# Writing out TensorE's loop over pairs of head groups in an attention stage

## The edit

The outer loop on TensorE over pairs 1 to 3 becomes a Python loop, so that the code of all pairs stands in the program one after the other. The pair's number, from which the values of the waits are made, is then a constant. The inner loop of seven turns, the order of the instructions and the programs of the other engines stay.

```diff
                 for gp in range(2):
                     group(0, gp)
-                with pe.Fori(1, groups // 2) as pair:
+                for pair in range(1, groups // 2):
                     for gp in range(2):
                         group(pair, gp)
```

## The program it belongs to

```python
scores = jnp.einsum('bhqd,bhkd->bhqk', q / math.sqrt(HEAD_DIM), k)
scores = scores + attention_bias            # (2, 16, 2048, 2048) f32
scores = jnp.where(src_mask, -jnp.inf, scores.astype(jnp.float32))
probs = jax.nn.softmax(scores, axis=-1).astype(v.dtype)
ctx = jnp.einsum('bhqk,bhkd->bhqd', probs, v)
```

## Where the time went without the edit

| what | value |
|---|---|
| median of 3 runs | 4188.16 us |
| the profiled execution's own time | 4188.23 us |
| its span in the profile | 4186.1 us |
| TensorE matmul busy | 4016.1 us (96%) |
| VectorE busy | 2815.3 us (67%) |
| ScalarE busy | 2380.0 us (57%) |
| GpSimd busy | 2378.8 us (57%) |
| mean granted TensorE clock | 0.98 |
| DMA | 871.70 MB, mean 208 GB/s |
| instruction queues (q8, q14) | 130 and 107 packets, 2.13 and 0.88 MB |

### Profiler output for the unedited kernel

One profiled execution on the slowest core, in us unless ns is written; L12 is line 12 of the kernel. 1 busy time (PEld: TensorE's weight loads), 2 busy tenths in 40 slices (PEclk: granted clock), 3 DMA queues, 4 the chain that ended last, 5 costly groups with the idle time before them and its releaser, 6 DMA issues. The chain is left out here.

```text
span 4186.1 us, 88822 instructions
## 1 busy us (share of the span) xinstructions
PE 4016.1 (96%) x35668; PEld 3255.8 (78%) x35732; DVE 2815.3 (67%) x3671; ACT 2380.0 (57%) x3406; POOL 2378.8 (57%) x987
## 2 busy tenths in 40 slices
PE   6996999999999999999999988999999999999967
PEld 4885888888888788887888877888888888888853
DVE  5664888888888888888888864444344344554436
ACT  3554888888888888887888843223233211311113
POOL 1114999999999899999999702222222011121106
PEclk9997999999999999999999999999999999999988
DMA  5888999999999899998998682001001200210032
GB/s 210 296 285 301 331 345 335 331 339 338 337 334 347 299 339 337 332 347 300 340 334 318 227 275 81 21 27 35 21 21 57 73 21 21 101 38 31 11 115 81
DMA packets 296529, 871.70 MB, mean 208 GB/s; under 512 B 37668, under 2 KB 120612, under 8 KB 227684
## 3 DMA queue, kind: packets, MB, share of 16 engines
q1 hardware_dynamic: 281060, 841.55, 57.0%
q10 hardware_dynamic: 14064, 24.13, 1.7%
q0 software_dynamic: 1168, 3.02, 0.2%
HBM read 759.54 MB, written 109.05 MB: 207 GB/s over the span
## 5 line engine op out<-in xcount | busy, mean ns | idle before, releaser
L640 POOL TENSOR_TENSOR scores<-scores,mask 128x2048 f32<-128x2048 f32 (+1 forms) x512 | 1961.0, 3878 | 125.2 <-DMA scores<-in_fside_Bx16xSxS 124.7
L741 DVE CUSTOM_DVE_ANT_0 scores<-ps_s,scores 128x2048 f32<-128x2048 f32 x512 | 1173.4, 2292 | 243.6 <-PE ps_s L655 145.0
L665 PE MATMUL ps_t<-ident,scores 128*128 128x128 f32 x8192 | 1094.8, 277 | 0.7 <-DVE probsT L748 0.7
L665 PEld LDWEIGHTS ps_t<-ident,scores 128*128 128x128 f32 x8192 | 921.3, 141 | 168.6 <-ACT probsT L775 62.3
L767 ACT ACTIVATE scores<-scores,neg_top 128x2048 f32<-128x2048 f32 x512 | 1027.1, 2006 | 36.4 <-DVE neg_top L741 26.9
L1272 ACT ACTIVATE act_out<-up,b 128x512 f32<-128x512 f32 x256 | 176.1, 688 | 969.2 <-PE up L127 969.0
L655 PE MATMUL ps_s<-keys,queries 96*128 96x512 f32 x2048 | 625.0, 426 | 47.9 <-DMA keys<-scratch_k 18.1
L748 DVE COPY probsT<-ps_t 128x512 f32<-128x512 f32 x1024 | 660.5, 686 | 6.6 <-PE ps_t L665 6.5
L775 ACT ACTIVATE probsT<-ps_t 128x512 f32<-128x512 f32 x1024 | 552.0, 589 | 33.7 <-PE ps_t L665 21.8
L700 PE MATMUL ps_pv<-probsT,values 128*32 128x128 f32 x16384 | 556.6, 276 | 0.9 <-DVE probsT L748 0.9
L700 PEld LDWEIGHTS ps_pv<-probsT,values 128*32 128x32 f32 x16384 | 419.1, 109 | 87.5 <-issue 87.4
(11 more groups left out here) (311 smaller groups left out, 5070.1 us busy)
## 6 DMA issues: line engine op xcount, KB each, us to landing
scores<-in_fside_Bx16xSxS SPq DMA_DIRECT2D x512, 1024.0 KB, 7.2
mask<-scratch_mask SPq DMA_DIRECT2D x128, 512.0 KB, 7.9
queries<-scratch_q SPq DMA_DIRECT2D x384, 64.0 KB, 3.2
keys<-scratch_k SPq DMA_DIRECT2D x96, 256.0 KB, 7.4
scratch_q<-parts SPq DMA_DIRECT2D x64, 256.0 KB, 4.6
scratch_k<-parts SPq DMA_DIRECT2D x64, 256.0 KB, 2.9
scratch_mask<-mask_rows SPq DMA_DIRECT2D x32, 512.0 KB, 5.0
xin<-in_x SPq DMA_DIRECT2D x8, 1024.0 KB, 7.2
```

What stands on the lines that cost most here:

```text
L640: pool.tensor_tensor(part, part, mask[:, it % 2, 0:pool_cols(n)], ALU.add).then_inc(masked.sem, 1)
L665: last = pe.transpose(ps_t[:, bank, i * P:(i + 1) * P], scores[:, slot, kt * P:(kt + 1) * P], ident[:])
L741: dve.tensor_tensor_reduce(out=part, in0=ps_s[:], in1=part, scale=-1.0, scalar=-LOW, op0=ALU.add, op1=ALU.min, accum_out=neg_top[:, n % HG ...
```

## On the chip

The kernel needs nearly the same time, 0.43% less.

The changed kernel takes 4173.29 us (median of 13 runs, 4171.02 to 4182.41), the kernel before 4192.34 us in the 13 runs now at hand. The ratio is 0.9957, with a 95% interval of 0.9949 to 0.9965: 18 us less, at least 14.7 and at most 21.4. The profiled execution has a span of 4169.1 us, against 4186.1 us before.

The account below looks back on a forecast made before the run. TensorE was taken to bound the attention stage; removing two stops and their slow steps saves 15.5 us, so 4188.2 - 15.5 = 4172.7 us, between 4167.5 and 4179.5, faster by over 0.2% with 0.88.

Parts of the forecast that it names:

- TensorE bounds the attention stage, so its stops come off the end: Attention, 700 to 1200 us: TensorE's matmuls busy all 500.00 us, so its 12.0 us of stops come straight off the end.
- The two stops are the outer loop's two far jumps, waiting for code: Attention's L655 matmuls: stops of 5.94 and 6.07 us, 507.8 us apart, are far jumps back whose code is brought in again.
- The slow step behind a stop is a fallen clock: TensorE's step after each stop takes 5.84 and 6.24 us against 4.31, as if the clock fell in the pause.
- Fresh code is read ahead in time, so the starts of groups 4 to 7 cost nothing: Written-out code on TensorE: added code should be read ahead in time, as at pair 1 near 878 us, without a pause.
- The rival of four new stops, 31 us: TensorE waits at starts of groups 4 to 7, four times 7.75 us: 31 us lost, 4204 us; slower given 0.04.
- The sum, 5.94 + 1.53 + 6.07 + 1.93 = 15.5 us, with nothing added: TensorE in attention: each far jump's stop plus its slow step's excess, 15.5 us saved together, no new cost.
- GpSimd and the DMA engines keep up without the pauses: Attention: both lose a breather in each pause, but kept up through a 500 us window without one; no cost.

## Looking back

### Why the prediction held, and which of its terms was off

The main cause of the measured outcome: the hardware loop over pairs of head groups jumped back twice over 32 steps of code, about 224 KB, which had to be fetched again. (A step is the work on one head-tile, about 7 KB of code by the 14 packets of 16 KB for 32 steps.) Each time TensorE, which sets the pace of this stage, stood still for 6 us, with an instruction packet coming in during the pause, and then ran its first step in part at the lower clock. Writing the loop out removes both jumps, and brings in no more code, since each turn of the loop had fetched its 14 packets anew. The kernel takes 18 us less of 4192 (ratio 0.9957, 0.9949 to 0.9965).

- **TensorE bounds the attention stage, so its stops come off the end.** Right. With the change its matmuls are busy for 500.00 us of the 500 us from 1350 to 1850, across the place of the first stop, and attention, from first to last query-key matmul, went from 2032.8 to 2018.0 us. The span fell by 17.0 us, so nothing was lost behind the stage.
- **The two stops are the outer loop's two far jumps, waiting for code.** Right, and shown in several ways. In the trace of before, one 16 KB instruction packet comes in during the first stop, from 1380 to 1382 us, and one during the second, from 1888 to 1890 us; both stops end 3.1 us after the packet's start. With one of the two jumps kept, one stop of 6.25 us was left, and 8.4 us were saved instead of 18. And with an inner loop of 24 steps in place of 8, in the kernel without the outer loop, each of its 8 jumps stopped TensorE, 174 packets more came in, and the kernel took 4236.15 us. With 16 steps in that loop, 12 of the 16 jumps stopped TensorE, and the four that didn't fetched nothing. That the outer loop itself was costly is refuted: an outer loop round 8 steps, with 16 jumps, had no stop over 0.2 us, and attention took 6.3 us more, where 16 jumps at the price of the two far ones would have cost 124.
- **The slow step behind a stop is a fallen clock.** Right. TensorE was idle from 1378.27 to 1384.21 us; the granted clock was 1.00 (2.4 GHz) up to 1380 us, 0.50 (1.2 GHz) from 1381 to 1387 us, and 1.00 again from 1388 us. The two slow steps of 5.84 and 6.24 us are 4.31 us now.
- **Fresh code is read ahead in time, so the starts of groups 4 to 7 cost nothing.** Right at the starts themselves: pairs 2 and 3 begin without a pause. The rival of four new stops, 31 us, did not come. Two small pauses are new, 0.52 and 0.15 us. Both lie in pair 1 and at jumps back of its first inner loop, the first and the sixth; why there, no run shows.
- **The sum, 5.94 + 1.53 + 6.07 + 1.93 = 15.5 us, with nothing added.** In attention it measured 14.8 us: 4.9 up to the start of pair 2, 7.8 to the start of pair 3 and 2.0 behind it. So "nothing added" missed by 1.0 us, of which 0.3 us came back as the second jump and the last slow step gave slightly more than forecast: pair 1, with the two small pauses in it, takes 501.16 us, where before it took 506.09 - 5.94 = 500.15 us without its stop. The two turns of eight steps with a pause take 32.02 and 31.54 us instead of 31.24. The whole span shows 2.1 us more behind attention, in stages that the change leaves alone; no run isolates them. The medians, with 18 us (14.7 to 21.4), hold the forecast saving at their lower edge. The forecast time of 4172.7 us agrees with the 4173.29 us measured to 0.6 us partly by luck, since the kernel before measured 4 us more in the later runs than in the ones that the forecast started from.
- **GpSimd and the DMA engines keep up without the pauses.** Right. GpSimd's idle time in front of the mask additions went from 125.2 to 112.0 us, the breather that it lost; it is busy for 492.24 us of those 500, and no wait of TensorE for it shows, before or after.

### What to carry to other kernels

Look for "issue" stops on the engine that sets the pace, and see whether they stand one turn of a loop apart: then count the code of that turn and look whether an instruction packet lies inside the stop. On TensorE here, a loop of 8 steps (about 56 KB) jumped back for next to nothing, one of 24 or 32 steps paid a fetch at each turn, and a slow stretch as well. Such a long loop doesn't even save instruction traffic, since it fetched its whole turn anew each time. So unroll an outer loop of few turns that can't fit, and leave short inner loops alone: with three turns of 8 steps put into one, the kernel was slower by 59 us, with fewer jumps.

### What the runs showed of the hardware

- A loop of 8 steps (about 56 KB of code, by 14 packets of 16 KB for the 32 laid-out steps of a pair) jumps back without a stop, or with one of at most 0.5 us, and its code isn't fetched again at each turn: no packet comes in on q8 from 700 to 870 us of the kernel before, and from 360 to 2390 us 54 packets come in with the change, about the 56 that 128 laid-out steps need, while 512 steps are run. This differs from the Trainium skill, "Runtime: NRT & Kernel Launch", section "Instruction fetch mechanics", where a window of two 16 KiB pages is stated for branch targets; for TensorE the measurement decides, and shows a window of at least 56 KB, and of 112 KB in four jumps.
- At 16 steps (112 KB) 12 of 16 jumps stopped TensorE, and the other four fetched no packet; at 24 steps (168 KB) all 8 stopped it, at 32 steps (224 KB) both.
- One far jump cost 3.3 to 6.8 us of idle time in the 24-step loop, and 7.8 us in the mean with the slow step behind it. The length follows the packet: in all 23 long stops of the kernels here (2.8 to 7.6 us, with loops of 16, 24 and 32 steps) an instruction packet starts about 3.0 to 4.0 us before TensorE goes on, in 22 of them at most 3.6. What varies is when that packet starts, from 0.2 us before the last matmul ends to 4.3 us after. Why it starts early or late, and what fills the 3 us behind it, no run here takes apart.
